# Decoder layer on one core: the cross attention's keys and values of the even batches are projected in the quantising stage, and GpSimd squares and splits them in the attention

## The chip, the cores and the metric

The kernel runs on one core of one Trainium2 chip. The metric is the device time of one execution, in microseconds (us). Engines are named by their short names: PE (TensorE, matmuls), PEld (its weight loads), DVE (VectorE), ACT (ScalarE), POOL (GpSimd), SP (SyncE, which issues all DMAs here).

## The reference, cut to what matters

The whole is one decoder layer on x of 8 batches, 256 tokens, 512 features: an attention over a short condition, then the quantised paired attention below, then a gated MLP with a rank-16 modulation, with a layer norm after each. The part that the change is about:

```
xq  = fp8(x_ln / in_scale)                       # q, k, v of the self half: quantised inputs, quantised weights
q   = LN(xq @ wq),  k = LN(xk @ wk),  v = xv @ wv         # self half: 16 heads, 8 key/value groups, head size 128
qx  = LN(xqx @ wqx)
kx, vx = split(ctx @ w_kv_x.T);  kx = LN(kx)              # cross half: keys and values of the context, NOT quantised
out = softmax(q k^T / sqrt(128)) v,  softmax(qx kx^T / sqrt(128)) vx
y   = fp8(concat(out) / smooth) @ wproj
```

The context is float32, so a product with it is made of three matmuls in a rounded float format: high part by high part, high by low, low by high.

## The kernel before, in words

The kernel is a row of blocks with a barrier between them: the first attention, `quantise_inputs`, `attend`, `projection`, `modulation`, `gated_mlp`. In each block every engine runs its own written order, and waits on semaphores.

`quantise_inputs` (L1104 on) makes the transposed, normalised and quantised inputs of the self half. It goes through 24 items: 4 groups of 512 tokens, three inputs (q, k, v), two halves of the features. For each item ACT scales out of PSUM (`affine`, L1195) and takes a magnitude (L1210), and DVE clips and rounds in three steps (L1237, L1243, L1251); SP stores the result to `xs` in HBM. Per group PE only makes 16 transposes (L1187), and POOL normalises the next group's rows (`normalise_by_pool`, L1034).

`attend` (L1280 on) runs 64 units: 32 of the self half (4 pairs of key/value groups by 8 batches), then 32 of the cross half. It is software-pipelined by hand: in step n, PE projects the queries of unit n (L1462), the keys and values of units n-1 and n (L1479 self, L1485 cross; they share one PSUM bank), transposes queries and keys of unit n-1 (L1502, L1515), scores unit n-2 and n-3 (L1528), and transposes and weighs unit n-3 (L1545, L1557). The order within a step is: score(n-3,1), transpose_p(n-3,0), project_q(n,0), project_kv(n-1,1), transpose_q(n-1,0), weigh(n-3,0), score(n-2,0), transpose_p(n-3,1), project_q(n,1), project_kv(n,0), transpose_q(n-1,1), weigh(n-3,1), transpose_k(n-1). The second number is the half of the tokens or the group of the pair.

Three facts of that order matter. One PSUM tile, `pT_ps`, holds the transposed probabilities and then the transposed queries and keys, so transpose_q waits until DVE has made the low part of the probabilities (`low_p`, L1843). The high parts of the values, `v_hi`, lie in a ring of three units, so unit d may write them only when both halves of unit d-3 are weighed:

```
wait(act, weighed, GP * (d - NV) + GP)      # values(), in ACT's step d + 1
```

And POOL makes q_hi, q_lo, k_hi, k_lo and the powers of the variances, in its own order, `low_q(n-2,1)` early in step n for the score of step n+1.

`projection` (L1909 on) quantises the concatenated output and multiplies it by 32 blocks of weights, with 16 row tiles that are added, normalised and stored; the rows of x1 come through two buffers. `modulation` begins with the load of the first rows, their squares, POOL's power and the normalising, all before its first transpose. `gated_mlp` (L2684 on) begins with the split of all rank-16 rows by DVE (L2916, L2918) before the low parts of the weights (L2861), and ends with one group of four row tiles that is summed, normalised and stored as a whole.

## Time and profile before

| what | us |
|---|---|
| median of 3 runs | 2745.22 (2739.46 to 2745.91) |
| the profiled execution: its time | 2745.0 |
| its span | 2743.0 |
| quantising block, start to start of the attention | 361.0 to 470.1 |
| attention, self half / cross half | about 470 to 995 / 995 to 1570 |
| projection / modulation / MLP | 1570 to 1857 / 1857 to 2173 / 2173 to 2743 |

All times within the kernel are counted from the span's start in this one execution. PE is busy for 2465.9 us of the span; a share of PE's time is a mean over stages, and the rows further down give it by stage. "Idle before" in a row is the time in which that engine stood still just ahead of the instruction, with what ended it.

### The profile page before, as it was taken

The page shows a single profiled execution, that of the slowest core. Times are in us where ns is not written, and L with a number is a line of the kernel's source. Part 1 is how long each engine was busy: PE and PEld are TensorE (multiplying, and loading weights), DVE is VectorE, ACT ScalarE, POOL GpSimd, SP SyncE. Part 2 cuts the span into 40 slices and gives each one's busy share as a digit, 9 for nine tenths or more (in the row PEclk, how much of TensorE's full clock was granted, in tenths as well). Part 3 has the DMA queues.
Part 4 walks back from the last instruction along what each step waited for, and adds up shares of the span by engine and source line. Part 5 has one row for each costly group of instructions (what it writes and reads, how often), then busy time and mean ns, then how long its engine had stood idle before and what let it go on. Part 6 is the DMA issues. An engine that isn't in the chain of part 4 may idle for free. (4 is left out here: it accounts for less than half of the span.)

```text
span 2743.0 us, 45235 instructions
## 1 busy us (share of the span) xinstructions
PE 2465.9 (90%) x15656; PEld 2093.0 (76%) x15672; DVE 1886.9 (69%) x3144; ACT 1555.3 (57%) x3854; POOL 1098.6 (40%) x1104
## 2 busy tenths in 40 slices
PE   6788712999999999999999979986999799999998
PEld 4566512898898988888888768865999688888886
DVE  5999876888888887777766679775998712121222
ACT  3999865777777776676766644223777512121211
POOL 2233152666666665555655500442443211111111
PEclk7999855999999999999999989997999899999999
DMA  4211238445455544343333134334321222222112
GB/s 166 111 49 47 90 97 265 155 155 175 154 162 156 176 144 145 108 137 108 100 107 95 60 106 150 103 104 142 100 78 38 90 86 95 75 96 73 62 62 92
DMA packets 210273, 309.47 MB, mean 113 GB/s; under 512 B 46880, under 2 KB 137632, under 8 KB 201504
## 3 DMA queue, kind: packets, MB, share of 16 engines
q1 hardware_dynamic: 210048, 306.59, 34.5%
q8 instruction: 127, 2.08, 0.3%
q14 instruction: 98, 0.80, 0.1%
HBM read 236.09 MB, written 70.45 MB: 112 GB/s over the span
## 5 line engine op out<-in xcount | busy, mean ns | idle before, releaser
L2771 POOL TENSOR_TENSOR s_a_r<-s_a_f,s_a_r 128x512 fp32r<-128x512 f32 x64 | 82.5, 1289 | 459.1 <-ACT s_a_r L2850 459.1
L1462 PE MATMUL at_pq_ps<-pa_w_hi,pa_xq 128*128 128x512 f32 x512 | 212.2, 414 | 32.8 <-POOL at_k_sq L1753 30.9
L2933 DVE TENSOR_TENSOR s_a_f<-s_g_s,s_u_ps 128x512 f32<-128x512 f32 x64 | 44.0, 688 | 286.6 <-PE s_u_ps L2802 264.7
L1631 ACT ACTIVATE ro_x<-at_s_ps,at_nmax 128x256 f32<-128x256 f32 x512 | 236.7, 488 | 5.2 <-DVE at_nmax L1820 5.2
L1641 ACT CAST at_pT_hi<-at_pT_ps 128x1024 fp32r<-128x1024 f32 x128 | 130.2, 1017 | 176.5 <-PE at_pT_ps L1545 176.5
L1706 POOL TENSOR_TENSOR at_q_rs<-at_q_var,at_half 128x4 f32<-128x4 f32 x128 | 128.9, 1007 | 240.4 <-DVE at_q_var L1776 240.4
L1820 DVE TENSOR_REDUCE at_nmax<-at_s_ps 128x4 f32<-128x1024 f32 x128 | 156.6, 1223 | 76.6 <-PE at_s_ps L1528 70.9
L1713 POOL TENSOR_TENSOR at_k_rs<-at_k_var,at_half 128x2 f32<-128x2 f32 x128 | 146.0, 1141 | 143.7 <-DVE at_k_var L1783 143.6
L1462 PE MATMUL at_pq_ps<-pa_w_lo,pa_xq 128*128 128x512 f32 x512 | 201.4, 393 | 0.0
L2791 PE MATMUL s_g_ps<-ff_xT,s_w 128*128 128x512 f32 x768 | 192.0, 399 | 9.5 <-DVE s_w L2861 9.5
L2802 PE MATMUL s_u_ps<-ff_xT,s_w 128*128 128x512 f32 x768 | 189.1, 395 | 0.0
L2846 ACT ACTIVATE s_g_s<-s_g_ps 128x512 f32<-128x512 f32 x64 | 38.2, 597 | 253.9 <-PE s_g_ps L2797 253.9
L2791 PEld LDWEIGHTS s_g_ps<-ff_xT,s_w 128*128 128x128 f32 x768 | 145.9, 190 | 44.8 <-DVE s_b_w L2918 9.7
L2816 PE MATMUL s_d_ps<-s_w,s_a_r 128*128 128x512 f32 x768 | 177.0, 389 | 0.0
L1843 DVE TENSOR_TENSOR at_pT_lo<-at_pT_ps,at_pT_hi 128x1024 fp32r<-128x1024 f32 x128 | 156.1, 1220 | 28.1 <-ACT at_pT_hi L1641 28.1
L2802 PEld LDWEIGHTS s_u_ps<-ff_xT,s_w 128*128 128x128 f32 x768 | 144.5, 188 | 34.3
L1485 PE MATMUL at_pkv_ps<-pa_w_hi,pa_xkv 128*128 128x512 f32 x512 | 168.4, 390 | 1.2 <-DVE at_kn L1802 1.2
L2816 PEld LDWEIGHTS s_d_ps<-s_w,s_a_r 128*128 128x128 f32 x768 | 144.2, 188 | 30.5
L1735 POOL TENSOR_TENSOR at_q_lo<-at_q_f,at_q_hi 128x512 fp32r<-128x512 f32 x128 | 166.4, 1300 | 0.2
L1835 DVE TENSOR_TENSOR ro_x<-ro_x,at_rden 128x1024 f32<-128x1024 f32 x128 | 156.4, 1222 | 2.3
L1528 PE MATMUL at_s_ps<-at_k_hi,at_q_hi 128*128 128x256 f32 x512 | 149.7, 292 | 0.1
L2850 ACT CAST s_a_r<-s_a_f 128x512 fp32r<-128x512 f32 x64 | 39.8, 622 | 192.7 <-DVE s_a_f L2933 192.7
(298 smaller groups left out, 7826.4 us busy)
## 6 DMA issues: line engine op xcount, KB each, us to landing
pa_xkv<-xs SPq DMA_DIRECT2D x64, 1024.0 KB, 5.0
pa_xq<-xs SPq DMA_DIRECT2D x64, 512.0 KB, 3.9
ff_xT<-xnT SPq DMA_DIRECT2D x32, 1024.0 KB, 6.8
cat<-at_cat SPq DMA_DIRECT2D x128, 128.0 KB, 1.8
sh_raw<-cat SPq DMA_DIRECT2D x64, 256.0 KB, 2.8
xs<-qi_xo SPq DMA_DIRECT2D x48, 256.0 KB, 2.8
sh_raw<-in_wproj SPq DMA_DIRECT2D x32, 256.0 KB, 3.2
xnT<-s_xT SPq DMA_DIRECT2D x16, 512.0 KB, 4.0
```

The lines of the kernel that those rows point to most:

```text
L1462: last = nc.tensor.matmul(pq_ps[j][:, :], xq[d % NX][:, k, tok], w[:, par, k, 0:QC], start=(k == 0 and y == 0), stop=(k == KB - 1 and y == 1))
L1485: last = nc.tensor.matmul(pkv_ps[:, :], xkv[d % NKV][:, i - 1, k, tok], w[:, par, k, QC:WC], start=(k == 0 and y == 0), stop=(k == KB - 1 ...
L1528: last = nc.tensor.matmul(s_ps[:, i, :], q[u][:, i * P:(i + 1) * P], k[:, keys], start=(a == 0), stop=(a == 2))
L1631: last = nc.scalar.activation(e[u][:, i, :], s_ps[:, i, :], ACT.Exp, bias=nmax[u][:, i:i + 1], accum_out=den[u][:, i:i + 1])
L1713: nc.gpsimd.tensor_tensor(k_rs[:, j, :], k_var[:, j, :], half[:, 0:2], ALU.pow).then_inc(k_scaled, 1)
L1735: nc.gpsimd.tensor_tensor(q_lo[u][:, :], q_f[u][:, :], f32(q_hi[u][:, :]), ALU.subtract).then_inc(q_ready[u], 1)
L1820: nc.vector.tensor_reduce(nmax[u][:, :], s_ps[:, :, :], axis=AX.X, op=ALU.max, negate=True).then_inc(max_ready, 1)
L1835: nc.vector.tensor_tensor(pn[u][:, :, :], e[u][:, :, :], rden[u][:, :].unsqueeze(2).to_broadcast([P, 4, KEYS]), ALU.mult).then_inc(p_ready, 1)
L1843: nc.vector.tensor_tensor(pT_lo[:, :, :, :].rearrange("p a i c -> p (a i c)"), pT_ps[:, :, :, :].rearrange("p a i c -> p (a i c)"), f32(pT ...
L2791: nc.tensor.matmul(g_ps[u % 2][:, :], w[0][y][:, k, cols], xT[z][:, k, :], start=(k == 0 and i == 0), stop=False)
L2802: last = nc.tensor.matmul(u_ps[u % 2][:, :], w[1][y][:, k, cols], xT[z][:, k, :], start=(k == 0 and i == 0), stop=(k == KB - 1 and i == 2))
L2816: last = nc.tensor.matmul(d_ps[j][:, :], a_r[y][:, f, j * P:(j + 1) * P], w[2][z][:, f, :], start=(f == 0 and i == 0), stop=(f == FB - 1 a ...
```

## The change

1. A new class `ContextKeys` (short name `X`) runs inside `quantise_inputs`. It loads the context of the four even batches and the key and value columns of `w_cross` of all four pairs, centres and splits them, projects them (32 events of 12 matmuls each, into two PSUM tiles) and stores the results to a new HBM tensor `kvx`. ACT takes 24 of the 32 events out of PSUM, DVE 8, each at a place in its own order that a table sets. PE's transposes now share six PSUM tiles instead of eight, the store ring of the quantised items shrinks from a tile for each of the three inputs to a ring of three items, and POOL's normalising is cut into halves with other work between them.
2. In `attend`, units of the cross half with an even number skip project_kv. Their keys and values are loaded from `kvx` into `kvr` (two buffers in SBUF). POOL instead of ACT squares the keys and makes `v_hi`, at two places of its step n. The context is split and stored for the odd batches alone. The input rings are shorter: `xkv` two buffers instead of three, `cat` three instead of five.
3. `projection` has four buffers for the rows of x1, and the first batch of `modulation` (load, squares, power, normalising: class `BatchRows`, short `M`) is done at its end. `modulation` loads a small constant for the MLP, and clears `b_raw` itself instead of in a block of its own.
4. `gated_mlp` splits the first weights ahead of most of the rank-16 rows, and its last group is summed, normalised and stored in two halves.

The diff, cut to its core:

```diff
+class ContextKeys:
...
+    UNITS = [(half, b, i) for half in range(2) for b in range(0, NB, 2) for i in range(2)]
+    EVENTS = 2 * len(UNITS)
...
+    def project(self, pe, e):
+        (half, b, i), j, v = self.UNITS[e // 2], e % 2, e // 4
+        pe.wait_ge(self.ready, 2 * half + i + 1)
+        pe.wait_ge(self.c_lo_ready, v + 1)
+        wait(pe, self.evacuated[j], e // 2)
+        tok = slice(j * P, (j + 1) * P)
+        for k in range(KB):
+            for y, (c, w) in enumerate(((self.c_hi, self.hi), (self.c_hi, self.lo), (self.c_lo, self.hi))):
+                last = self.nc.tensor.matmul(self.ps[j][:, :], c[v % 2][:, k, tok], w[:, i, k, :],
+                                             start=(k == 0 and y == 0), stop=(k == KB - 1 and y == 2))
+        last.then_inc(self.done, 1)
...
+    def evacuate_wait(self, eng, e):
+        eng.wait_ge(self.done, e + 1)
+        wait(eng, self.stored[e % 3], 16 * (e // 3))
...
+    def evacuate_by_act(self, act, e):
+        self.evacuate_wait(act, e)
+        self.nc.scalar.copy(self.out[e % 3][:, :], self.ps[e % 2][:, :]).then_inc(self.evacuated[e % 2], 1)
...
-        xo = m.sb("xo", [P, K - 1, KB, TG])
+        xo = m.sb("xo", [P, XO, 2, TG])
         y3 = m.sb("y3", [P, 2, KB, TG], BF16)
-        xT_ps = [m.ps(f"xT_ps{i}", [P, TG]) for i in range(2 * KB)]
+        xT_ps = [m.ps(f"xT_ps{i}", [P, TG]) for i in range(RING)]
+        X = ContextKeys(nc, m, W, U, A, kvx_d)
         ident_ready, rsc_ready, cols_ready, xT_done = (m.sem(n) for n in ("ident_ready", "rsc_ready", "cols_ready", "xT_done"))
...
+        def events(q):
...
+            return [e for e in range(X.EVENTS) if 32 + 5 * e + (10 if 2 * e >= X.EVENTS else 0) in range(8 * q, 8 * q + 8)]
...
+        def by_dve(e):
+            return e % 4 == 3
...
+        WEIGHTS_IN, SUMS, HIGHS = {6: 2, 7: 3}, {1: 0, 2: 1, 10: 2, 11: 3}, {2: 0, 3: 1, 13: 2, 14: 3}
+        TRANSPOSES = {4: 1, 13: 2, 20: 3}
+        LOWS = {3: 0, 4: 1, 13: 2, 14: 3}
+        CONTEXTS_IN, CONTEXTS = {0: 1, 3: 2, 5: 3, 9: 4, 11: 5, 14: 6, 16: 7}, {2: 0, 4: 1, 7: 2, 9: 3, 13: 4, 15: 5, 18: 6, 20: 7}
...
-            for n in range(1, NTG):
-                R.inverse_deviation(pool, n)
-                R.normalise_by_pool(pool, n)
+            X.centre(pool, 0)
+            X.centre(pool, 1)
+            X.low_context(pool, 0)
+            R.inverse_deviation(pool, 1)
+            R.normalise_by_pool(pool, 1, range(J))
+            X.low_context(pool, 1)
+            X.low_context(pool, 2)
+            R.inverse_deviation(pool, 2)
+            R.normalise_by_pool(pool, 2, range(J // 2))
+            X.low_context(pool, 3)
+            R.normalise_by_pool(pool, 2, range(J // 2, J))
+            X.centre(pool, 2)
+            X.centre(pool, 3)
+            X.low_context(pool, 4)
+            R.inverse_deviation(pool, 3)
+            R.normalise_by_pool(pool, 3, range(J // 2))
+            X.low_context(pool, 5)
+            R.normalise_by_pool(pool, 3, range(J // 2, J))
+            X.low_context(pool, 6)
+            X.low_context(pool, 7)
...
+            for e in range(X.EVENTS):
+                if e in TRANSPOSES:
+                    transpose_rows(TRANSPOSES[e], range(KB))
+                X.project(pe, e)
...
+                for e in events(q):
+                    X.store(sp, e)
+            X.wait_stored(sp)
...
+        def projected(d):
+            return d >= SELF and d % 2 == 0
...
+                if projected(d):
+                    if slot(d) >= 2:
+                        sp.wait_ge(k_normed, J * (d - 4) + J)
+                        sp.wait_ge(v_ready, J * (d - 4) + J)
+                    sp.dma_start(kvr[slot(d) % 2][:, :, :], kvx_d[pair, b // 2]).then_inc(kvr_in[slot(d) % 2], 16)
+                    return
...
 
             def project_kv(d, j):
-                if not exists(d):
+                if not exists(d) or projected(d):
                     return
                 kind, pair, b = place(d)
-                par, t = (kind * PAIRS + pair) % 2, J * d + j
-                pe.wait_ge(xkv_in[d % NKV], 16 * (d // NKV) + 16)
+                par, x = (kind * PAIRS + pair) % 2, units_here(d)
+                pe.wait_ge(xkv_in[x % NKV], 16 * (x // NKV) + 16)
+                t = J * d + j - (J if j == 0 and projected(d - 1) else 0)
                 wait(pe, k_normed, t)
...
+            def square_projected(d, j):
+                if not exists(d) or not projected(d):
+                    return
+                t = J * d + j
+                wait_keys(pool, d, j)
+                wait(pool, k_summed, t)
+                keys = keys_values(d, j)[:, 0:KC].rearrange("p (s c) -> p s c", c=HD2)
+                nc.gpsimd.tensor_tensor(k_sq[:, :, 0:HD2], keys, keys, ALU.mult).then_inc(k_squared, 1)
+            def high_projected(d, j):
+                if not exists(d) or not projected(d):
+                    return
+                wait_keys(pool, d, j)
+                wait(pool, v_hi_ready, J * d + j)
+                wait(pool, weighed, GP * (d - NV) + GP)
+                nc.gpsimd.tensor_copy(v_hi[:, d % NV, j, :], keys_values(d, j)[:, KC:2 * KC]).then_inc(v_hi_ready, 1)
...
                 deviation_q(n, 0)
+                square_projected(n, 0)
+                high_projected(n, 0)
...
                 high_q(n - 1, 0)
+                square_projected(n, 1)
+                high_projected(n, 1)
...
+            M.squares(dve, 0)
             for p in TAIL:
                 post(p)
+                if p == TILES - 2:
+                    M.normalise(dve, 0)
...
+                for js in ((range(JT),) if n < N - 1 else (GROUPED[LAST][1], GROUPED[LAST + 1][1])):
+                    for fs in (range(FB - 1), (FB - 1,)):
+                        pe.wait_ge(a_split, FB * n + fs[-1] + 1)
+                        for j in js:
+                            if n and fs[0] == 0:
+                                pe.wait_ge(summed, JT * (n - 1) + j + 1)
+                            for f in fs:
+                                for i, (y, z) in enumerate(parts):
...
+            dve.wait_ge(ln_in, 16)
+            weights_lo(0, (0,))
             dve.wait_ge(b_in, 48)
-            nc.vector.tensor_copy(b_w[:, :], b_raw[:, :]).then_inc(b_hi, 1)
-            dve.wait_ge(b_hi, 1)
-            nc.vector.tensor_tensor(b_w[low, :], b_raw[low, :], f32(b_w[low, :]), ALU.subtract).then_inc(b_ready, 1)
-            dve.wait_ge(ln_in, 16)
-            weights_lo(0)
+            split_rank(slice(0, FC), 0)
             split_modulation(0)
+            weights_lo(0, (1,))
             split_down(0)
+            split_rank(slice(FC, FF), 1)
             for T in range(1, NTG):
```

What the first table does to POOL's order in the quantising block, as a difference (`-` before, `+` after; `kw_raw` holds weights, `c_lo` the low part of the context, `ro_x` the rows):

```order
 L954 TENSOR_TENSOR sh_raw<-sh_raw,sh_w_means 128x768 x4
+L1157 TENSOR_TENSOR qi_kw_raw<-qi_kw_raw,qi_k_means 128x8x128 x2
+L1187 TENSOR_TENSOR qi_c_lo<-qi_craw,qi_c_hi 128x1024
 L1022 TENSOR_SCALAR ro_ve<-ro_mv 128x4
 L1023 TENSOR_SCALAR ro_nmu<-ro_mv 128x4
```

Ahead of the power and the normalising of the second group there now stand two centrings and one low part. In ACT's order after, about the tenth item of that block (`kv_out` is an event taken out of PSUM, `yb` and `c` are the two steps of an item, `y` the cross query's):

```order
L1369 ACTIVATE qi_yb<-qi_xT_ps,qi_a_b,qi_a_w 128x512 x2
L1183 CAST qi_c_hi<-qi_craw 128x1024
L1384 ACTIVATE qi_c<-qi_yb 128x1024
L1208 COPY qi_kv_out<-qi_kv_ps 128x512 x2
L1369 ACTIVATE qi_y<-qi_xT_ps,qi_a_b,qi_a_w 128x512
```

Before, the same place had these, over and over:

```order
L1195 ACTIVATE qi_yb<-qi_xT_ps,qi_a_b,qi_a_w 128x512 x2
L1210 ACTIVATE qi_c<-qi_yb 128x1024
L1195 ACTIVATE qi_y<-qi_xT_ps,qi_a_b,qi_a_w 128x512
L1195 ACTIVATE qi_yb<-qi_xT_ps,qi_a_b,qi_a_w 128x512 x2
L1210 ACTIVATE qi_c<-qi_yb 128x1024
```

The copies out of PSUM and the context's high part stand between the two steps of an item. In the cross half of the attention, POOL's order around the start of an even step, before (`q_rs` and `k_rs` are powers of variances):

```order
L1721 CAST at_q_hi<-at_q_f 128x512
L1706 TENSOR_TENSOR at_q_rs<-at_q_var,at_half 128x4
L1735 TENSOR_TENSOR at_q_lo<-at_q_f,at_q_hi 128x512
L1706 TENSOR_TENSOR at_q_rs<-at_q_var,at_half 128x4
L1713 TENSOR_TENSOR at_k_rs<-at_k_var,at_half 128x2
L1728 CAST at_k_hi<-at_k_f 128x512
```

and after:

```order
L1940 CAST at_q_hi<-at_q_f 128x512
L1925 TENSOR_TENSOR at_q_rs<-at_q_var,at_half 128x4
L1949 TENSOR_TENSOR at_k_sq<-at_kvr 128x2x128
L1957 CAST at_v_hi<-at_kvr 128x256
L1971 TENSOR_TENSOR at_q_lo<-at_q_f,at_q_hi 128x512
L954 TENSOR_TENSOR sh_raw<-sh_raw,sh_w_means 128x768
L1925 TENSOR_TENSOR at_q_rs<-at_q_var,at_half 128x4
L1932 TENSOR_TENSOR at_k_rs<-at_k_var,at_half 128x2
```

The square and the `v_hi` copy of unit n now stand ahead of `q_lo` of unit n-2.

## Rows read from the trace of the kernel before

**Rows 1.** The page, part 1: busy time, share, instructions.
```profile
PE 2465.9 (90%) x15656; PEld 2093.0 (76%) x15672; DVE 1886.9 (69%) x3144; ACT 1555.3 (57%) x3854; POOL 1098.6 (40%) x1104
```

**Rows 2.** Windows: busy time (instructions) by engine, PEclk, DMA share, GB/s.
```profile
361.00:470.08 109.08, 14.70 (x64) 13.10 (x64) 87.41 (x126) 72.48 (x100) 50.85 (x31) 0.50 0.61 198
436.00:461.00 25.00, 3.67 (x16) 3.27 (x16) 19.15 (x21) 17.63 (x23) 0.30 (x1) 0.50 0.90 307
470.08:1045.00 574.92, 566.04 (x3778) 511.04 (x3779) 493.11 (x731) 424.50 (x1106) 381.66 (x374) 1.00 0.51 162
1045.00:1570.00 525.00, 521.49 (x3043) 454.69 (x3043) 377.67 (x578) 353.85 (x940) 298.96 (x302) 1.00 0.34 107
```

**Rows 3.** Lines in the quantising block: form, busy us, mean ns, idle.
```profile
L1195 ACT ACTIVATE qi_yb<-qi_xT_ps,qi_a_b,qi_a_w 128x512 bf16<-128x512 f32 x48 | 35.1, 780 | 16.6 <-PE qi_xT_ps L1187 16.6
```

**Rows 4.** Timeline, the quantising block: start us, duration us, what.
```profile
389.87 1.57 ACT L1195 ACTIVATE qi_yb<-qi_xT_ps,qi_a_b,qi_a_w 128x512 bf16<-128x512 f32 x2 [2.86 <-PE qi_xT_ps L1187]
...
459.27 2.35 DVE L1251 SCALAR_TENSOR_TENSOR qi_xo<-qi_c,qi_t 128x1024 f32<-128x1024 bf16 x2
...
470.08 0.20 POOL L81 MEMSET at_ident<- 128x128 f32 x1 [33.77 <-POOLq L108]
...
471.93 0.63 PE L1462 MATMUL at_pq_ps<-pa_w_hi,pa_xq 128*128 128x512 f32 x1
472.36 0.63 PE L1462 MATMUL at_pq_ps<-pa_w_lo,pa_xq 128*128 128x512 f32 x1
```

**Rows 5.** Timeline of PE, one cross unit.
```profile
1303.79 0.36 PE L1528 MATMUL at_s_ps<-at_k_hi,at_q_hi 128*128 128x256 f32 x1
...
1308.01 0.39 PE L1485 MATMUL at_pkv_ps<-pa_w_hi,pa_xkv 128*128 128x512 f32 x1
...
1310.73 0.60 PE L1502 MATMUL at_pT_ps<-at_ident,at_qn 128*128 128x128 f32 x4
...
1316.71 0.39 PE L1485 MATMUL at_pkv_ps<-pa_w_hi,pa_xkv 128*128 128x512 f32 x1
...
1321.04 0.39 PE L1557 MATMUL at_o_ps<-at_pT_hi,at_v_lo 128*128 128x512 f32 x1
...
1321.62 0.36 PE L1528 MATMUL at_s_ps<-at_k_hi,at_q_hi 128*128 128x256 f32 x1
```

**Rows 6.** Timeline, POOL and DVE in the same unit.
```profile
1315.24 1.29 POOL L1735 TENSOR_TENSOR at_q_lo<-at_q_f,at_q_hi 128x512 fp32r<-128x512 f32 x1
...
1321.20 1.01 POOL L1706 TENSOR_TENSOR at_q_rs<-at_q_var,at_half 128x4 f32<-128x4 f32 x1 [3.24 <-DVE at_q_var L1776]
...
1307.90 1.22 DVE L1843 TENSOR_TENSOR at_pT_lo<-at_pT_ps,at_pT_hi 128x1024 fp32r<-128x1024 f32 x1
...
1316.12 1.22 DVE L1843 TENSOR_TENSOR at_pT_lo<-at_pT_ps,at_pT_hi 128x1024 fp32r<-128x1024 f32 x1 [0.36 <-ACT at_pT_hi L1641]
```

**Rows 7.** Lines of POOL in the cross half.
```profile
L1721 POOL CAST at_q_hi<-at_q_f 128x512 fp32r<-128x512 f32 x57 | 34.8, 610 | 0.0
```

**Rows 8.** The tile craw, self half: duration ns min/median/max.
```profile
L1667 ACT CAST at_c_hi<-at_craw x8: 1048/1058/1062, 557.2 to 1008.8; 128x1024 fp32r<-128x1024 f32 x8
L1748 POOL TENSOR_TENSOR at_craw<-at_craw,at_c_hi x8: 2397/2880/3377, 561.5 to 1013.3; 128x1024 f32<-128x1024 f32 x8
```

**Rows 9.** Timeline, projection to modulation.
```profile
1847.81 0.75 DVE L2106 SCALAR_TENSOR_TENSOR sh_raw<-s_o_ps,s_scale,sh_raw 128x512 f32<-128x512 f32 x1 [3.40 <-DMA sh_raw<-x]
...
1867.16 1.08 PE L2344 MATMUL s_f_ps<-s_ident,s_xn 128*128 128x128 f32 x4 [19.13 <-DVE s_xn L2555]
...
1872.17 1.22 PE L2353 MATMUL s_f_ps<-s_xT,s_qk_w 128*128 128x256 f32 x4 [1.40 <-DVE s_xT L2565]
```

**Rows 10.** Timeline, start and end of the MLP.
```profile
2179.67 5.46 PE L2791 MATMUL s_g_ps<-ff_xT,s_w 128*128 128x512 f32 x12 [9.52 <-DVE s_w L2861]
...
2728.24 2.05 DVE L2892 TENSOR_TENSOR s_acc<-s_acc,s_d_ps 128x512 f32<-128x512 f32 x3 [8.12 <-PE s_d_ps L2816]
...
2737.30 0.37 SPq L2750 DMA_DIRECT2D out_y<-s_acc  x1
```

More of the change, by code:

```diff
@@ L1358, in context_step @@
         def context_step(n):
-            return query_step(n - 1)
+            b = query_step(n - 1)
+            return b // 2 if b is not None and b % 2 else None
         @block.sync
@@ L2232, in load @@
             def load(b):
-                if not exists(b):
-                    return
-                wait(sp, normed, b)
-                sp.dma_start(x[:, :, :], x_v[b]).then_inc(x_in, 16)
+                if b and exists(b):
+                    M.load(sp, b)
             def store_inputs(b):
```

497 lines of the change are left out of this document (326 added, 171 removed).

## The prediction

> **What bounds the kernel now.** I read the page's busy times first [rows 1]: PE is busy for 2466 of 2743 us, so time is to be had only where PE waits, or by taking matmuls off it where it does not. Then the windows by stage [rows 2]. The reader is to see two kinds of stage. In the attention PE is the bound: busy 521.5 of 525 us in the cross half, and 566.0 of 574.9 in the window over the self half (and some cross units), with DVE at 72%, ACT at 67% and POOL at 57% of the cross half. In the quantising block, 109 us long, PE works 14.7 us at PEclk 0.50 (its level of 1.2 GHz), and DVE (87 us) and ACT (72 us) set the pace, with POOL's normalising once per group. So the main change moves work from the first kind to the second. The question is at what rate of exchange.
>
> The profiled execution took 2745.0 us, the median of the runs is 2745.2, so the sum against the profile stands for the median too.
>
> **Part 1: matmuls taken out of the cross half.** The timeline of PE gives the price [rows 5]. Twelve matmuls of project_kv run from 1308.01 to 1310.73, 2.72 us, and the unit from 1303.79 to 1321.62 is 17.83 us with no idle. A unit has two such runs, 5.44 us; 16 even units of the cross half lose both: 16 x 5.44 = 87.0 us. That is the most this part can give, if nothing else is late.
>
> *What is late next.* Of each pair of adjacent steps, one loses the run behind project_q(n,0) and the other the one behind project_q(n,1), so every step is shorter by one run and PE would need 15.1 us. But that run stood between project_q and transpose_q, and transpose_q shares the PSUM tile of the probabilities: it must wait for DVE's low_p. In the row of before, the first low_p of the unit starts at 1307.90 and takes 1.22 us, to 1309.12 [rows 6]; PE was free of project_q at 1308.01 [rows 5]. With the run gone PE waits 1.1 us there. The second low_p ends at 1317.34, and the run of that half starts at 1316.71: 0.6 us. Each pair pays both once: 16 x 1.7 = 27 us.
>
> *The added wait.* POOL now makes v_hi of unit n in its step n, second in order, ahead of low_q(n-2,1). The ring has three units, so that copy waits for weigh(n-3,1), which is next to last in PE's step n. Before, ACT did it a step later, when that was long past. In the trace low_q(n-2,1) ran at 1315.24, and the weighing that now gates it ended at 1321.43 (start 1321.04, 0.39 us) [rows 5, 6]; PE's next score, which needs this q_lo, started at 1321.62. After the change POOL starts at 1321.5, copies v_hi (half of a 610 ns cast [rows 7], 0.33), then low_q (1.29), so the score starts at 1323.2: PE waits 1.6 us in each even unit, 16 x 1.6 = 26 us. Behind the waiting copy stand the centring of weights and the powers q_rs and k_rs, on which DVE's normalising and transpose_q wait; in the two even steps of each of three octets that also centre weights I take 0.7 us more, 4 us in all. Squares by POOL are paid from its idle time (43% of the cross half).
>
> Net: 87 - 27 - 26 - 4 = 30 us gained. The bounds: 60 if POOL's wait were hidden altogether; 5 if the three waits, 57 us, cost 1.4 times as much.
>
> **Part 2: the same matmuls in the quantising block.** PE must do 32 events of 12 matmuls: 32 x 2.72 = 87 us at full clock. At the block's present clock matmuls start 0.43 us apart (471.93 and 472.36 [rows 4]), 5.1 us an event, 164 us in all; but an engine that works without a pause has the granted 1.00 of the attention [rows 2], so I take the full price once events run. An event cannot start before its weights are loaded, summed, centred and split by four engines in turn, and its place in ACT's order is the fifth item. ACT gets 24 evacuations (the nearest row is a scaling of the same size out of PSUM, 780 ns [rows 3], so at most 19 us), 8 weight casts and 8 context casts (1.06 us each [rows 8], 17 us): 36 us at most. POOL gets 8 low parts (2.4 to 3.4 us, median 2.9 [rows 8]) and 4 centrings, some 31 us. DVE gets 20 us.
>
> Laid out by hand item by item: before, item 6 starts at 389.87 and the last item ends at 461.6 [rows 4]. After, item 6 waits for three things before it, two weight pairs prepared, events 0 to 3 (the first at the low clock) and POOL's normalising, which starts 12 us later behind two centrings and a low part: I get 405, or 15 us later. From there the items come at the pace of 1.6 events each, with evacuations that ACT does in order and two PSUM tiles: an item with two events cannot be under 5.5 us, one with one event takes 3.6 to 4.5. That makes 5.1 us an item for 18 items, 92 us, to 497, and 6 us for the last item's rounding and the last event: 503 against 461.6, so the block grows by 42 us (16 by a later start, 26 by a slower pace). Bounds: below, PE's own work: 87 us and three groups' transposes (11 us) from about 389 on end at 487, so +25; above, half the events at the low clock, +80.
>
> **The smaller parts.** (a) The self half splits the context of four batches instead of eight; the window's idle on PE is 8.9 us with the start-up [rows 2], I take 2 gained (0 to 6). (b) Projection and modulation: four buffers end the 3.40 us wait for a row at 1847.81 [rows 9], but DVE's squares now wait in front of the last three tiles for a load issued only then, some 4 us, so the block ends about 4 us later. In exchange modulation's first transpose is ready at once instead of at 1867.16; the first projection at 1872.17 [rows 9] is then bound by its weights at about 1869: 3 gained (8 gained to 3 lost). (c) MLP start: the split of all rank rows stood ahead of the first weights' low parts, and PE waited to 2179.67 [rows 10], then crawled. With the order turned the modulation rows are last to come: 4 gained (1 to 6). (d) MLP end: from 2728.24 to the store at 2737.30 [rows 10] four tiles are added, normalised and stored together. Halved, only two tiles are behind the last matmul and the last store is half as large: 4 gained (2 to 5).
>
> **Sum.** +42 - 30 - 2 - 3 - 4 - 4 = -1, so 2744 from 2745.0. The two large terms cancel within their error. I put the point at 2743.
>
> **Where the skill bears.** Rows first: GpSimd's low part of the same form takes between 2397 and 3377 ns [rows 8], beside a working DVE. By the Trainium skill, "GPSIMD Engine Reference", Specifications, GpSimd shares its SBUF interfaces with VectorE and they contend when a DVE instruction has two SBUF inputs. The trace's spread agrees. That rule speaks against the change, since it loads both engines at once in the quantising block; taken at the worst row for all added low parts the block would be 8 x 0.5 = 4 us longer, 2748.
>
> On the DMAs the row shows 307 GB/s at a share of 0.90 in the busiest stretch of the block [rows 2]. The Trainium skill, "DMA: Bandwidth & Descriptors", Specifications, gives about 358 GB/s as the limit of HBM for one core; by it the added 16.8 MB would be an estimated 47 us instead of 55 by the row. No run here shows that limit reached in this block.
>
> **Rivals.**
> - *Faster: the POOL wait is covered and the block stays near PE's floor.* For it: POOL idles 43% of the cross half, and PE's clock rises with steady work. Against it: the wait sits between two neighbours in PE's own order, with 0.2 us between them. Then the block costs 28 and the cross half gives 56: 2745 + 28 - 56 - 13 = 2704. Chance 0.27.
> - *Slower: the block runs at the low clock.* PE's events pause for weights, contexts and ACT, and each pause lets the clock fall, as in the whole block now (0.50 [rows 2]). It decides if half of the events run at 0.43 us a matmul: 16 x 5.1 + 16 x 2.7 = 125 us instead of 87, and with the same gaps the block grows by 80: 2745 + 80 - 43 = 2782. Chance 0.19. From +43 on the whole is a loss.
> - *The DMAs bound the block.* It moves 109 us x 198 GB/s = 21.6 MB now; kvx (8.4), weights (4.2) and contexts (4.2) make 38.4 MB, of which 1 MB of keys goes. At 307 GB/s that is 122 us, under the 151 that I forecast; but stores come back later, and the rings of three items wait. If they are served at 230 GB/s the block is 163 us: +54, and 2745 + 54 - 43 = 2756. Chance 0.09.
> - *The forecast:* both large terms near their value, 2728 to 2758. Chance 0.45.
>
> **Numbers.** A change of 0.3% is 8.2 us, about what can be told from none here. Below 2737: 0.15 of the forecast's case, 0.25 of the faster rival, 0.02 of the DMA case: 0.42. Within 2737 to 2753: 0.20 + 0.02 + 0.02 = 0.24. Above: 0.10 + 0.19 + 0.05 = 0.34. The range from 2703 to 2782 leaves out the far ends of both rivals; the forecast's own is 2728 to 2758.
>
> **What would show it.** In the windows, the block from 361 ends near 512 instead of 470, with PE busy about 105 us and PEclk above 0.85; below 0.75 the slow rival is right. In the cross half, PE's wait at the score, ended by POOL's q_lo, 16 times 1.6 us; if the waits list shows none, that term is wrong. PE's transposes of queries wait 1 us on DVE's low parts. A pair of cross units takes 33.5 us, not 35.7 (and not 30.2). The start of the MLP's first matmul comes 4 us sooner after its block's start, and the last store is issued 2 to 4 us sooner after the last matmul. The prediction is wrong as a whole if the block's growth or the cross half's gain is off by over 20 us without the other making up for it.

## The result and the profile after

The changed kernel takes 2792.8 us (median of 4 runs, 2791.5 to 2799.7) against 2743.1 us of the kernel before in the same session. The ratio is 1.0181, with a 95% interval from 1.0165 to 1.0197. It is slower by 50 us, and the time lies above the predicted range. The profiled execution has a span of 2797.9 us against 2743.0, so 55 us have to be found in the trace. Five of them belong to these two executions and not to the change: the one after is 7 us longer than its median, the one before 2 us.

Stage by stage, read from the first instruction of GpSimd in each stage:

| stage | before, us | after, us | difference | forecast |
|---|---|---|---|---|
| up to the quantising block | 361.0 | 360.1 | -0.9 | 0 |
| quantising block | 109.1 | 186.9 | +77.8 | +42 |
| attention, to the projection's first instruction | 1131.9 | 1116.6 | -15.3 | -32 |
| projection and modulation | 571.5 | 575.7 | +4.2 | -3 |
| MLP to the end | 569.5 | 558.5 | -11.0 | -8 |

In the eleven later executions with the same projection and modulation that stage takes 568.1 to 572.2 us (569.2 in e4 and 569.4 in e5 below), so its +4 is of this one execution, and the change is worth about -2 there.

The page of the profile after, busy times:

```profile
PE 2501.1 (89%) x15672; PEld 2104.1 (75%) x15672; DVE 1935.1 (69%) x3170; ACT 1558.5 (56%) x3826; POOL 1158.2 (41%) x1178
```

The windows of the profile after, over the quantising block, and in the last row from the first projection of unit 33 to the end of the attention (window, length, busy time of PE, PEld, DVE, ACT and POOL, granted clock, DMA share, GB/s); [rows 2] has the same view of before:

```profile
360.00:400.00 40.00, 11.98 (x40) 9.86 (x41) 35.78 (x58) 24.23 (x35) 30.47 (x18) 0.53 0.47 146
400.00:420.00 20.00, 18.19 (x86) 14.38 (x85) 11.82 (x19) 13.60 (x20) 7.91 (x5) 1.00 0.39 132
420.00:440.00 20.00, 16.66 (x76) 12.77 (x75) 13.53 (x12) 12.49 (x17) 12.06 (x8) 1.00 0.91 277
440.00:460.00 20.00, 12.36 (x44) 9.38 (x41) 12.09 (x18) 8.03 (x12) 2.00 (x1) 0.83 0.66 223
460.00:480.00 20.00, 12.38 (x44) 9.71 (x44) 18.15 (x15) 14.57 (x20) 16.88 (x10) 0.74 0.41 135
480.00:500.00 20.00, 15.03 (x63) 11.71 (x62) 10.38 (x11) 10.26 (x14) 4.69 (x2) 0.83 0.94 324
...
520.00:547.00 27.00, 14.09 (x52) 10.58 (x50) 12.18 (x13) 9.11 (x13) 0.00 (x0) 0.82 0.72 233
...
1083.80:1663.70 579.90, 507.73 (x2955) 430.69 (x2954) 438.19 (x631) 371.89 (x983) 367.74 (x388) 0.98 0.31 95
```

The reader is to see that from 440 on PE, DVE and ACT are each busy for only part of a window, but for DVE between 460 and 480 (18.15 of 20 us). Before, ACT and DVE were the busiest. From 400 on PE has a granted clock of 0.74 to 1.00. Over the whole block it is 0.80, with PE busy for 115 us; the prediction had named above 0.85 and 105 us as the sign of its own case, and below 0.75 as that of the slow rival, and the trace lies between the two. By these rows the engines seem to wait for each other more than for PE's work; e10 below tests that. For what they wait, the list of waits of the same block says (engine, waiting line, what released it, us in total, times, longest):

```profile
POOL qi_c_lo L1187 <- ACT qi_c_hi L1183: 50.1, 6, 12.3
ACT qi_kv_out L1208 <- DMA kvx<-qi_kv_out: 44.2, 11, 8.1
...
PE qi_kv_ps L1198 <- DVE pa_w_lo L1177: 34.8, 2, 27.2
...
DVE qi_kv_out L1212 <- DMA kvx<-qi_kv_out: 20.1, 6, 6.9
```

ACT and DVE wait 64 us for stores of the tiles into which they evacuate the projected keys and values. Of PE's 34.8 us, 27.2 are the start, which the prediction had put into the later start of item 6. The longest row of the list, GpSimd's wait for the high part of the context, was taken away in no run. Why the stores come late is seen in the timeline of the profile after (start, duration, engine, what, idle time before it and its end):

```profile
394.27 12.81 SPq L1267 DMA_DIRECT2D xs<-qi_xo  x4
397.22 0.59 ACT L1208 COPY qi_kv_out<-qi_kv_ps 128x512 f32<-128x512 f32 x1 [6.09 <-PE qi_kv_ps L1198]
...
400.24 0.59 ACT L1208 COPY qi_kv_out<-qi_kv_ps 128x512 f32<-128x512 f32 x1 [2.42 <-PE qi_kv_ps L1198]
...
404.96 1.22 DVE L1431 SCALAR_TENSOR_TENSOR qi_xo<-qi_c,qi_t 128x1024 f32<-128x1024 bf16 x1
407.13 1.03 SPq L1140 DMA_DIRECT2D kvx<-qi_kv_out  x2
...
410.23 0.69 DVE L1212 COPY qi_kv_out<-qi_kv_ps 128x512 f32<-128x512 f32 x1 [4.05 <-DMA kvx<-qi_kv_out]
411.07 0.47 PE L1198 MATMUL qi_kv_ps<-pa_w_hi,qi_c_hi 128*128 128x512 f32 x1 [0.73 <-DVE qi_kv_out L1212]
```

The first tile is full at 397.8. SyncE works in its written order and stands at the store of an item's quantised rows, for which DVE's rounding must be done (404.96 to 406.2); only then, at 407.13, it issues the store of the tile. DVE waits for it till 410.23, and behind DVE PE waits for the PSUM tile. With three tiles and one or two evacuations in an item this is a loop: SyncE waits for the rounding of an item, the rounding stands behind an evacuation on DVE or ACT, and the evacuation waits for a store that SyncE has not issued. SyncE's own waits over the block say the same (before, the same wait was 68.4 us in all, but no such tile hung on it):

```profile
SPq L1267 <- DVE qi_xo L1431: 109.7, 21, 16.7
```

A second cost shows on DVE. Its busy time in the block rose from 87.4 to 121.8 us, by 34, where the prediction added 20. The added operations do take 20.9 us (9.8, 5.5, 4.9 and 0.7 by the rows of the block). The rest is old work that has become slower, above all the second step of the rounding. By tile (duration ns min/median/max, first and last start), before and after, with two cases from the timeline after:

```profile
L1243 DVE SCALAR_TENSOR_TENSOR qi_t<-qi_c,qi_yb x24: 1210/1218/1227, 372.9 to 458.1; 128x1024 f32<-128x1024 bf16 x24
L1424 DVE SCALAR_TENSOR_TENSOR qi_t<-qi_c,qi_yb x24: 1206/1225/2922, 373.4 to 533.2; 128x1024 f32<-128x1024 bf16 x24
...
433.66 2.00 POOL L1157 TENSOR_TENSOR qi_kw_raw<-qi_kw_raw,qi_k_means 128x1024 f32<-128x1024 f32 x1 [1.74 <-DVE qi_k_means L1151]
433.82 2.92 DVE L1424 SCALAR_TENSOR_TENSOR qi_t<-qi_c,qi_yb 128x1024 f32<-128x1024 bf16 x1
...
460.94 2.35 POOL L1187 TENSOR_TENSOR qi_c_lo<-qi_craw,qi_c_hi 128x1024 fp32r<-128x1024 f32 x1 [12.01 <-ACT qi_c_hi L1183]
461.85 2.52 DVE L1424 SCALAR_TENSOR_TENSOR qi_t<-qi_c,qi_yb 128x1024 f32<-128x1024 bf16 x1 [3.35 <-ACT qi_c L1384]
```

Seven of the 24 start during one of GpSimd's added centrings or low parts. They take 2.52 to 2.92 us, and each ends 1.1 us after GpSimd's operation does; the other 17 take 1.21 to 1.23. No run shows what these 34 us cost the block.

In the cross half the timeline of PE after reads:

```profile
1295.47 0.39 PE L1705 MATMUL at_pkv_ps<-pa_w_hi,pa_xkv 128*128 128x512 f32 x1
...
1313.08 0.39 PE L1681 MATMUL at_pq_ps<-pa_w_lo,pa_xq 128*128 128x512 f32 x1
1314.01 0.66 PE L1722 MATMUL at_pT_ps<-at_ident,at_qn 128*128 128x128 f32 x4 [0.54 <-DVE at_pT_lo L2083]
...
1315.90 0.60 PE L1735 MATMUL at_pT_ps<-at_ident,at_kn 128*128 128x128 f32 x4
1318.25 0.39 PE L1748 MATMUL at_s_ps<-at_k_hi,at_q_hi 128*128 128x256 f32 x1 [1.75 <-POOL at_q_lo L1971]
...
1322.41 0.39 PE L1681 MATMUL at_pq_ps<-pa_w_lo,pa_xq 128*128 128x512 f32 x1
1324.18 0.63 PE L1722 MATMUL at_pT_ps<-at_ident,at_qn 128*128 128x128 f32 x4 [1.38 <-DVE at_pT_lo L2083]
...
1330.17 0.39 PE L1705 MATMUL at_pkv_ps<-pa_w_hi,pa_xkv 128*128 128x512 f32 x1
```

All three waits that were forecast are there, at their places. This pair of units takes 34.70 us (1295.47 to 1330.17); the mean of the pairs is 34.8, against 2 x 17.83 = 35.66 in [rows 5] and a forecast of 33.5.

### The profile page after: what moved, and what is told of

The parts are those of the page before. It is cut to its first block and busy times, and to the rows that moved or that the text cites. A ratio compares the mean times of both kernels' runs of the same rounds, so it can differ in the third digit from the quotient of the medians.

```text
span 2797.9 us, 45413 instructions
## 1 busy us (share of the span) xinstructions
PE 2501.1 (89%) x15672; PEld 2104.1 (75%) x15672; DVE 1935.1 (69%) x3170; ACT 1558.5 (56%) x3826; POOL 1158.2 (41%) x1178
## 5 line engine op out<-in xcount | busy, mean ns | idle before, releaser
L3067 PE MATMUL s_g_ps<-ff_xT,s_w 128*128 128x512 f32 x768 | 186.3, 392 | 6.1 <-DVE s_w L3139 5.2
L1748 PE MATMUL at_s_ps<-at_k_hi,at_q_hi 128*128 128x256 f32 x512 | 151.2, 295 | 28.3 <-POOL at_q_lo L1971 28.1
L658 ACT ACTIVATE s_e_f<-s_s_ps,s_nmax,s_q_s 128x256 f32<-128x256 f32 x256 | 141.8, 568 | 9.7 <-DVE s_nmax L763 7.8
```

The lines of the kernel that those rows point to most:

```text
L658: last = nc.scalar.activation(e_f[:, g % 2, i, :], s_ps[g % 2][:, i, :], ACT.Exp, bias=nmax[:, h:h + 1], scale=q_s[par][:, h:h + 1], accum ...
L1748: last = nc.tensor.matmul(s_ps[:, i, :], q[u][:, i * P:(i + 1) * P], k[:, keys], start=(a == 0), stop=(a == 2))
L3067: nc.tensor.matmul(g_ps[u % 2][:, :], w[0][y][:, k, cols], xT[z][:, k, :], start=(k == 0 and i == 0), stop=False)
```

## The experiments

Times are medians; "before" was run beside each (2742.0 to 2745.5 us). The block is the quantising block; the attention is counted from GpSimd's first instruction to PE's last transpose of probabilities (before 1121.8, after 1106.8 us). Block and attention are read from one execution each. Where nothing in it was changed, the block took 183.8 to 186.9 us (after, e3, e7, e9), so a difference under some 3 us tells nothing.

**e1_ring7.** Seven tiles for the stores instead of three (the first load of the second tile of keys moves into the attention).

```
-        self.out = [m.sb(f"kv_out{i}", [P, 2 * KCOLS]) for i in range(3)]
+        self.out = [m.sb(f"kv_out{i}", [P, 2 * KCOLS]) for i in range(7)]
```

> The changed kernel with seven tiles for the projected keys and values in the quantising block instead of three (their space comes from the second tile of keys of the self half, whose first load moves to the start of the attention). Theory A, the loop of stores: in the changed kernel ACT waited 44.2 us and DVE 20.1 us for stores of these tiles, and an event can be evacuated only when the one three before it is stored. With seven the waits go, and the block falls from 187 us to 140 to 160 us; the whole is 2750 to 2768 us. Theory B, the engines' pace (two PSUM tiles, ACT's order, GpSimd's low parts): the waits move to other causes and the block stays at 180 us or more, 2786 us or more. Theory C, the DMA rings' bandwidth: as B, with DMA shares above 0.9 through the block.

Measured: 2777.0 us (ratio 1.0123, 1.0106 to 1.0140), block 168.3 us. The waits for stores are gone (ACT's largest is now 26.9 us for PE's matmuls, then 22.1 for contexts). The block shrank by 19 us (the median by 16), not by 27 or more: theory A has the cause right and its size too large, and the time falls between the two theories' ranges. B and C are refuted as the whole story.

**e2_stores_first.** SyncE's order alone.

```
-                        store(n, i, h)
                         q = n * PER + i * H + h
                         for e in events(q + 1):
                             X.store(sp, e)
+                        store(n, i, h)
```

> The changed kernel with one edit in SyncE's order: the stores of the keys and values of item q+1 stand ahead of the store of the quantised rows of item q, not behind it. Theory A1, it is the order: SyncE holds a finished tile back until another item's rounding is done, so with the order turned the three tiles come free 5 to 8 us sooner and the block shortens by 15 to 35 us: 2758 to 2778 us. Theory A2, it is the number of tiles: a store takes 3.2 us from issue to landing and two events fall into an item, so three tiles are too few in any order: less than 10 us gained, 2783 us or more. Theory B (pace): no change, 2788 to 2798.

Measured: 2776.6 us (1.0112, 1.0094 to 1.0130), block 168.3 us, the same 19 us with three tiles. So A1: the late issue cost the time. Waits for stores remain (ACT 17.0 us in place of 44.2, DVE 7.2 in place of 20.1), yet the block is no longer than e1's, which has none.

**e3_low_q_first.** GpSimd's order in the attention alone.

```
+                low_q(n - 2, 1)
                 square_projected(n, 0)
                 high_projected(n, 0)
-                low_q(n - 2, 1)
```

> The changed kernel with one edit in GpSimd's order in the attention: low_q(n-2,1) ahead of square_projected(n,0) and high_projected(n,0), not behind them. Theory A: PE's wait at the score for q_lo goes, which costs 1.75 us by the waits and some 0.35 us more in the starts of the matmuls around it, 16 times: 34 us less, 2759 us; the pair of cross units takes 32.8 us instead of 34.85. Theory B: the wait moves (the values of the projected unit come late, and with them the keys' transposes or the next projection), so less than 15 us is gained: 2778 us or more. The waits for low_p at the transposes of queries stay in both, 27 us.

Measured: 2781.3 us (1.0139, 1.0122 to 1.0156), attention 1090.9 us, 16 less. PE's waits in its cross half:

```profile
PE at_pT_ps L1722 <- DVE at_pT_lo L2083: 43.8, 32, 2.4
```

The wait for q_lo is gone altogether, as A says, but the wait for low_p has grown from 28.3 us (29 times) to 43.8. Half of what was freed was waited for elsewhere. The gain by medians (0.42%, 11.5 us) is theory B's; this execution is 6 us shorter than its median.

**e4_ends_only.** The kernel before with only the projection, modulation and MLP of the changed one.

```
+class BatchRows:
...
-def projection(nc, x1, x2, V):
+def projection(nc, x1, x2, V, M):
```

> The kernel before with only the later blocks of the change: projection with row buffers of its own, modulation, start and end of the MLP. Quantising and attention are those of before. By the stages of the two traces (projection +5.5, modulation -1.3, MLP -11.0) the sum is -7 us: 2737 us. By the prediction's terms it is -11: 2733 us. A rival: the 11 us of the MLP come from what was loaded earlier in the changed attention, and then it is 0.

Measured: 2732.5 us, ratio 0.9954 (0.9941 to 0.9967): faster than before by 13 us. The MLP takes 559.9 us, projection and modulation 569.2. The prediction had -11 for these parts, and by the stages of this trace they give -12. Nothing in it hangs on the changed attention. This is the version that beats both kernels. The whole loss, 50 + 13 = 63 us by medians, is thus of the main part.

**e5_all_three.** e1 and e3 together, and the stores issued by ACT right behind its evacuation (those of DVE's eight events a little later, the last one by SyncE).

```
                     if not by_dve(e):
                         X.evacuate_by_act(act, e)
+                        X.store(act, e)
```

> The changed kernel with three edits together: seven tiles for the projected keys and values, their stores issued from ACT's own queue right behind its evacuations (so that SyncE's order plays no part), and low_q(n-2,1) first in GpSimd's order in the attention. By the traces of the runs before, seven tiles alone and the order alone each take the block from 187 to 168 us. Theory A, stores are one cost of several: with both, ACT and DVE wait for no store of these tiles any more and the block is 150 to 165 us; with 16 us from the attention the whole is 2750 to 2762 us. Theory B, what is left after the first edit is another bound (weights of the second half, loads of the contexts, the pace of ACT): the block stays at 165 to 170 us and the whole at 2762 to 2768.

Measured: 2763.8 us (1.0073, 1.0057 to 1.0090), block 167.2, attention 1096.9. No wait for these stores is left, and the block is as in e1 and e2: theory B. The two cures of the loop don't add up. Its price is 16 to 20 us: 187 less 167 to 168 by this trace of the changed kernel, 184 less 168 by the shortest unchanged block, and 16 by the medians of e1 and e2. What bounds the block now is the next question, and this list of PE's waits from 440 to 480 us names one candidate:

```profile
PE qi_kv_ps L1198 <- DVE pa_w_lo L1177: 13.2, 2, 12.1
```

**e6_no_kvx_stores.** The changed kernel without the 32 stores; the attention loads other data of the same size, so the projected keys and values are left out of the result.

```
-        sp.dma_start(self.kvx_d[2 * half + i, b // 2, :, j, :], self.out[e % 3][:, :]).then_inc(self.stored[e % 3], 16)
-        wait(eng, self.stored[e % 3], 16 * (e // 3))
```

> The changed kernel without the 32 stores of the projected keys and values and without the waits for them (left out of the computation: the attention loads as many bytes of other data of the same size in their place). It shows all that the stores cost in the block, as transfers and as waits. Theory A, only the loop of waits costs: the block is 160 to 168 us as with seven tiles. Theory B, the 8.4 MB of transfers cost as well, since they hold up the loads of contexts and weights: 145 to 158 us. Theory C, the loop was no cost of its own: 180 us or more.

Measured: 2762.9 us (1.0070, 1.0055 to 1.0085), block 156.9 us: theory B. 30 us go with the stores. The loop's share, by e1 and e2, is 19 of them in the block, which leaves 11 for the transfers (10 against the block of e5).

**e7_act_values.** GpSimd's squares and value copies given back to ACT.

```
-                square_projected(n, 0)
-                high_projected(n, 0)
```

> The changed kernel with one part undone: squares and value high parts of the projected units are made by ACT, at the places where they were before, and GpSimd has none of them. Theory A, the wait for q_lo comes from GpSimd's copy in front of it: it goes, as with low_q first, and ACT (67% busy) takes the work: the attention is 12 to 20 us shorter, 2773 to 2781 us. Theory B, ACT's order delays the high parts of probabilities, on which low_p and PE wait: the waits for low_p grow by as much, and the time is 2788 to 2800 us.

Measured: 2777.3 us (1.0126, 1.0111 to 1.0141), attention 1090.6 us: theory A, and the same attention as e3. Here too the waits for q_lo are gone and those for low_p are 40.4 us. So moving this work to GpSimd, in the order it has there, was itself a loss of 15 us; ACT had room for it.

**e8_one_matmul.** The kernel before, with 1 matmul in place of 12 for keys and values of even cross units.

```
+                    if d % 2 == 0:
+                        steps = steps[:1]
```

> The kernel before with the keys and values of the cross half's even units projected by 1 matmul instead of 12 (the other products are left out of the computation); nothing else differs, and quantising is untouched. It shows what taking the matmuls off PE is worth when nothing takes their place. 32 runs x 11 matmuls x 0.227 us are 80 us. Theory A: each run's place is taken by the wait for low_p, 2.24 us a pair by the starts of the matmuls in the changed kernel, 36 us in all: 44 us gained, 2701 us. Theory B: DVE's chain is the next bound and the waits grow to what they are with low_q first, some 50 us and more: 30 us gained or less, 2715 us or more. Theory C: no wait, 80 us gained, 2665 us.

Measured: 2694.2 us, ratio 0.9824 (0.9810 to 0.9839): 48 us gained, attention 1070.5 us, 51 less. Theory A, at the good end:

```profile
PE at_pT_ps L1504 <- DVE at_pT_lo L1845: 24.7, 32, 2.4
```

The matmuls taken out are 80 us of PE's time and bring 48: 32 are lost again, with no other work moved. The list shows 24.7 of them as the wait for low_p. With the 0.16 us or so that each of its 32 waits hides (worked out below), an estimate is 30.

**e9_dve_psum.** e3, with DVE's two operations on projected units reading the (stale) PSUM tile. Since they now read that tile, PE's next projection waits for them again, as in the kernel before; that second edit can only cost time.

```
-                                        keys_values(d, j)[:, 0:KC].rearrange("p (s c) -> p s c", c=HD2),
+                                        pkv_ps[:, 0:KC].rearrange("p (s c) -> p s c", c=HD2),
```

> The kernel of e3_low_q_first (2781 us), in which DVE's two operations on projected keys and values (normalised keys, value low parts) read the PSUM tile instead of the loaded SBUF tile; the data are stale, so the projected units' keys and values are left out of the computation, the instructions are as many. In the changed kernel the normalising took 791 ns in the mean from SBUF and 415 ns from PSUM, and it stands right before low_p, on which PE waits. Theory A, DVE pays for reading SBUF beside a working GpSimd: the normalising goes back to 415 ns, PE's waits for low_p fall from 43.8 to 28 to 34 us, and the attention is 10 to 16 us shorter: 2765 to 2771 us. Theory B, the 0.4 us lie beside waits for ACT and cost nothing: 2778 to 2784 us.

Measured: 2769.9 us (1.0092, 1.0077 to 1.0107), attention 1081.7, 9 less than e3 (11 less by the medians): theory A, just under its range in the attention. In the changed kernel the same operation on the same line took, by source (line, form, count, busy us, mean ns):

```profile
L2042 DVE TENSOR_TENSOR at_kn<-at_kvr,at_k_rs 128x256 f32<-128x256 f32 x32 | 25.3, 791 | 0.0
...
L2042 DVE TENSOR_TENSOR at_kn<-at_pkv_ps,at_k_rs 128x256 f32<-128x256 f32 x32 | 13.3, 415 | 0.0
```

In e9 all of the cross half take 407 to 425 ns. PE waits less for low_p, and a little for q_lo again:

```profile
PE at_pT_ps L1722 <- DVE at_pT_lo L2083: 33.8, 32, 2.4
PE at_s_ps L1748 <- POOL at_q_lo L1971: 8.1, 16, 0.7
```

**e10_four_matmuls.** e5 with 4 instead of 12 matmuls in each projection of the block (the products with low parts are left out).

```
-            for y, (c, w) in enumerate(((self.c_hi, self.hi), (self.c_hi, self.lo), (self.c_lo, self.hi))):
+            last = self.nc.tensor.matmul(self.ps[j][:, :], self.c_hi[v % 2][:, k, tok], self.hi[:, i, k, :],
```

> The kernel of e5_all_three (2764 us; block 167 us) with 4 matmuls in each of the 32 projections of the quantising block instead of 12 (the products with the low parts are left out of the computation; the low parts are still made). 256 matmuls, 58 us of PE's time, go. Theory A, PE's work is not what the block is short of (it was busy 108 of 168 us, 13 of the rest waiting for weights): the block is 158 to 167 us. Theory B, PE is on the chain with ACT and its two PSUM tiles: 135 to 150 us.

Measured: 2761.4 us (1.0062, 1.0047 to 1.0077), block 164.7 against 167.2: theory A. Of the 58 us of matmuls PE's busy time shows 46 (62.2 us in the block for 108.1), since the granted clock in the block fell from 0.83 to 0.61. Their absence is worth 2.5 us, no more than two executions of one block differ by. PE's work is not what the block is short of.

**e11_double_stores.** e5 with every store issued twice.

```
+        sp.dma_start(self.kvx_d[2 * half + i + 4, b // 2, :, j, :], self.out[e % 7][:, :]).then_inc(self.stored[e % 7], 16)
```

> The kernel of e5_all_three with every store of projected keys and values issued twice, the second to a place of its own: 8.4 MB more to move in the block, with seven tiles. Leaving all 8.4 MB out took the block from 168 to 157 us. Theory A, the transfers' bytes cost, at 1.2 us a MB: the block is 174 to 182 us. Theory B, bytes are free as long as tiles are (share 0.5 to 0.75 for most of the block): 166 to 171 us.

Measured: 2775.2 us (1.0108, 1.0091 to 1.0125), block 176.0: theory A. 8.4 MB more cost 9 us in the block (11 by the medians), as 8.4 MB less gave 10 in e6; that is about 1.1 us a MB, though the mean share of the DMA engines in the block is not full.

**e12_no_second_weights.** e5 without preparing the third and fourth weight pair (the first two are used again, so these weights are left out of the result).

```
-        WEIGHTS_IN, SUMS, HIGHS = {6: 2, 7: 3}, {1: 0, 2: 1, 10: 2, 11: 3}, {2: 0, 3: 1, 13: 2, 14: 3}
+        WEIGHTS_IN, SUMS, HIGHS = {}, {1: 0, 2: 1}, {2: 0, 3: 1}
```

> The kernel of e5_all_three without the preparation of the third and fourth weight pair (their loads, sums, centring, high and low parts; the second half's projections use the first two pairs instead, so these weights are left out of the computation). In e5 PE waited 12.1 us at once for the low parts of the third pair, and was busy 7.9 of 20 us around it. Theory A, this hand-over is a cost of its own: the block is 147 to 157 us. Theory B, other work of the items fills the same time: 162 to 167 us.

Measured: 2756.2 us (1.0043, 1.0027 to 1.0059), block 157.4, 10 less (the median 8): theory A, half a us outside its range. In its profile PE's wait for these low parts is the 27.2 us of the start alone. The weights' own 2.1 MB go with them, which by e11's rate are 2 of the 10.

## Why the prediction was wrong

**The block's growth, +42 for +78, is the step that failed**, and in it the sentence "From there the items come at the pace of 1.6 events each". Its first half was right: item 6 starts at 406.3 us in the trace after, for a forecast of 405.

```profile
406.33 1.45 ACT L1369 ACTIVATE qi_yb<-qi_xT_ps,qi_a_b,qi_a_w 128x512 bf16<-128x512 f32 x2 [1.39 <-PE qi_xT_ps L1354]
```

From there to the last rounding at 537.85 us are 131.5 us for 18 items, where the forecast had 98 (18 x 5.1 and 6 for the last rounding). The pace had been worked out from the busy times of four engines. It left out the fifth one, SyncE, which has next to no busy time but an order, and whose stores free the tiles. The runs split the 78 us as follows: up to 20 for the loop of stores (186.9 to 167.2; e1, e2, e5), 10 for the transfers of the stores (e6, and e11 from the other side), 10 for the preparation of the second half's weights (e12, against e5), at most 2.5 for two thirds of the matmuls (e10, against e5). That leaves some 35 us for the rest: first weights, contexts, 32 evacuations, the other third, and DVE's slower old work. No run took any of these away, and which of them counts stays open. Without the loop the block would have grown by 58, still 16 over the forecast, and the transfers, which I had under the bound, are 10 of these. That the four shares can be added was not tried in one kernel; e6 starts from the changed kernel and e10 and e12 from e5.

**The rivals.** The slow-clock rival has the right size for the block (+80) and the wrong mechanism: over the block PEclk was 0.80, with 0.53 only in the first 40 us, and e10 shows that matmuls hardly count. That its size fits is luck. The DMA rival named both things that happened ("stores come back later, and the rings of three items wait") but priced them by bandwidth, at +54, with a chance of 0.09. The time itself, 2793, is 11 us above the slow rival. It lies there because the slow rival kept the full gain of the cross half beside a bad block; both bad at once was in no case of the prediction.

**The cross half, -30 for about -12**, was wrong in size and not in kind. From PE's transposes of the keys of unit 30 to those of unit 63 there are 587.5 us before (981.8 to 1569.3) and 575.7 after (1054.2 to 1630.0); by the pairs it is 16 x 0.85 = 13.6. Both forecast waits of PE are in the list: low_p 28.3 us over 29 times for a forecast of 27 over 32, and q_lo 28.1 us over 16 for 26. What was mis-sized is what a wait costs. The idle time in a trace begins at the modelled end of a matmul, but matmuls start 0.23 us apart and are shown 0.39 us long. By the starts in the timeline above, 1313.08 to 1314.01 is a loss of 0.93 - 0.23 = 0.70 us where the wait says 0.54; 1322.41 to 1324.18 is 1.54 for 1.38; and from the transposes of keys to the score are 2.35 us where a pair without the wait has 0.36, so 1.99 for 1.75. Together that is 4.2 us a pair instead of the 3.3 that were summed. With the forecast's 0.25 for centring it leaves 1.0 of 5.44 us in this pair.

The bound "60 if POOL's wait were hidden altogether" was too hopeful as well. e3 and e7 hide it and gain 16 us of attention, since low_p is then waited for longer. One reason was not in the prediction at all: DVE's normalising of projected keys now reads SBUF and takes 791 ns instead of 415, right before low_p in DVE's order. e9 gives 9 to 11 us for it. By the Trainium skill, "GPSIMD Engine Reference", Specifications, VectorE and GpSimd contend for their shared SBUF interfaces when a DVE instruction has two SBUF inputs. The prediction applied that rule to the quantising block only, and there to GpSimd's low parts alone (4 us), while the trace shows the cost on DVE, as above. The row of at_kn agrees with the rule: the form from SBUF took between 406 and 1065 ns. In the trace of e7 the six that run while GpSimd is idle take 415 to 419 ns, as from PSUM (one at 1320.59), and the 26 beside its casts, subtractions and centrings take 812 to 1432 (one of 0.83 us at 1311.71). So it is not SBUF by itself. In the changed kernel six ran beside the small power q_rs and took 406 to 411 ns, so that one does not slow it. Why the attention of e9 is still slower than that of e8 by 11 us, with 7 us fewer matmuls and the shorter self half of the next paragraph, is seen only as waits (33.8 + 8.1 us in place of 24.7); which of GpSimd's added operations makes them was not tried.

**The smaller parts.** The contexts of the self half gave 4.5 us for a forecast of 2: from the start of the attention to the transposes of unit 30's keys are 507.2 us for 511.7. One step in eight took 17.3 us before (549.3 to 565.5 is a step of 16.2, 565.5 to 582.8 the long one) and takes 16.2 like the others after. The long step is gone in every run with the changed attention and there in e4 and e8; that it comes from the contexts was not tried alone. Projection and modulation: -2 for -3 (e4). MLP: -10 to -11 for -8. The rows after, of its start and its end:

```profile
2241.20 4.37 PE L3067 MATMUL s_g_ps<-ff_xT,s_w 128*128 128x512 f32 x12 [5.17 <-DVE s_w L3139]
2247.84 0.80 PE L3075 MATMUL s_g_ps<-s_mr,s_b_w 96*128 96x512 f32 x1 [2.27 <-DVE s_mr L3149]
...
2786.77 1.52 PE L3095 MATMUL s_d_ps<-s_w,s_a_r 128*128 128x512 f32 x6
...
2787.36 5.80 SPq L3025 DMA_DIRECT2D out_y<-s_acc  x2
```

The first matmul comes 1.8 us after the stage's first instruction (2239.4) where it came after 6.2 in [rows 10]: 4.4 for a forecast of 4. The modulation rows are then waited for, 2.3 us, as foreseen. The last matmul ends at 2788.3, 9.6 us before the end of the span, against 12.8 before (2730.2 to 2743.0): 3.2 for 4. The remaining 3 us of the MLP are not explained by these rows.

**What was right.** The exchange that the prediction set out to price is as it says: 80 us of matmuls out of the cross half are worth 48 at best (e8), and it is mostly DVE's low_p that takes the rest (24.7 of 32 us as waits, some 30 by the estimate above). But even with all three repairs (e5) the block pays 58 us for an attention that gains 25, and e4's parts give 13 back, so this change did not win in any of the forms tried.

## What to carry to other kernels

When work moves into a stage whose engines "have room", write down the order of the queue that issues its stores as well, and ask for each buffer which instruction stands ahead of the store that frees it; a queue with no busy time can cost a tenth of the stage, as here (16 to 20 of 187 us). Price a new wait of PE by the starts of the matmuls on either side and not by the idle time shown, and give a freed wait only half its price until the next one behind it is known (e3: 28 us of wait gone, 16 more of the next). And look at where a moved operand now lies, and at what GpSimd does at that moment: the same DVE operation cost twice as much from SBUF beside a working GpSimd as from PSUM.

## What the runs showed of the hardware

- The same DVE operation on 128x256 f32 takes 415 ns from PSUM (407 to 425 in e9's cross half) and 406 to 1065 ns, 791 in the mean, from SBUF in the changed kernel. With GpSimd's added work given back to ACT (e7) it is 845 ns in the mean, so GpSimd's old work is enough to slow it; with GpSimd idle it takes 415 to 419 ns from SBUF too.
- A DVE operation with two SBUF inputs of 128x1024 that takes 1.21 to 1.23 us by itself took 2.52 to 2.92 us in the seven cases where it began during a GpSimd tensor_tensor of 2.0 to 2.4 us on 128x1024, and ended 1.1 us after that one each time. GpSimd's normalising of rows (128x512, one input) left this operation at 1.21 to 1.22 us, before and after, though before it stood beside 1.62 us in place of 1.22 for the last step of the rounding.
- Transfers cost time where they seem covered: 8.4 MB more or less in the block are 9 to 10 us, about 1.1 us a MB, in a block that moves 185 to 254 GB/s in the mean (e6 and e11), with windows of 0.39 to 0.94 share in the changed kernel.
- With a third of the matmuls in each projection (e10) the granted clock of the block falls from 0.83 to 0.61, and the block ends 2.5 us sooner.
